# A PE transpose of slots moved ahead of the first expert, and one group's search steps placed one position later

**Trace summary.** One profiled execution on the slowest core, in us unless ns is written; L12 is line 12 of the kernel. 1 busy time (PEld: TensorE's weight loads), 2 busy tenths in 40 slices (PEclk: granted clock), 3 DMA queues, 4 the chain that ended last, 5 costly groups with the idle time before them and its releaser, 6 DMA issues. The chain is left out here.

```text
span 2090.0 us, 31211 instructions
## 1 busy us (share of the span) xinstructions
PE 1741.2 (83%) x11293; PEld 1329.0 (64%) x11293; DVE 1389.6 (66%) x3309; ACT 876.3 (42%) x1573; POOL 831.9 (40%) x870
## 2 busy tenths in 40 slices
PE   7878999799979996884347999999999730997998
PEld 4456776577757775663236877777887500885776
DVE  4556896688767886772887787878531157457774
ACT  1222443244324441441645564646576343115553
POOL 1210454225522453255001545454588566004544
PEclk8868998799989997995568999999999965998999
DMA  4000011101111111022422657566667460541111
GB/s 144 20 23 20 22 62 35 61 11 53 53 40 34 33 43 33 23 65 75 124 39 59 173 148 181 147 172 154 181 173 183 90 193 22 162 142 36 42 50 61
DMA packets 237636, 176.68 MB, mean 85 GB/s; under 512 B 81212, under 2 KB 231716, under 8 KB 237356
## 3 DMA queue, kind: packets, MB, share of 16 engines
q1 hardware_dynamic: 208968, 145.00, 23.6%
q0 software_dynamic: 18432, 27.54, 6.2%
q10 hardware_dynamic: 10084, 2.15, 0.5%
HBM read 133.39 MB, written 41.26 MB: 84 GB/s over the span
## 5 line engine op out<-in xcount | busy, mean ns | idle before, releaser
L1403 PE MATMUL ps<-late,w 128*128 128x256 f32 x1536 | 360.4, 385 | 2.9 <-ACT late L1571 2.9
L1403 PEld LDWEIGHTS ps<-late,w 128*128 128x128 f32 x1536 | 285.1, 192 | 39.5 <-ACT late L1571 5.3
L1298 POOL DMA_INDIRECT acc<-late,token_index x96 | 166.7, 1736 | 232.5 <-DVE late L1738 206.9
L579 POOL TENSOR_TENSOR numerators<-numerators,eps_kv_sum 128x272 f32<-128x272 f32 x64 | 48.7, 761 | 416.2 <-DVE numerators L1011 415.6
L1571 ACT ACTIVATE late<-ps,b_columns 128x256 f32<-128x256 f32 x384 | 158.7, 471 | 123.5 <-PE ps L1403 122.9
L1289 POOL DMA_INDIRECT gathered<-hrow,token_index x96 | 100.7, 1049 | 123.1 <-DMA token_index<-idx_dram 94.5
L949 DVE TENSOR_REDUCE key_max<-ps 128x8 f32<-128x512 f32 x128 | 82.3, 684 | 92.8 <-PE ps L700 92.6
L1738 DVE TENSOR_SCALAR late<-ps,gathered,inverse_sums 128x256 f32<-128x256 f32 x96 | 47.7, 538 | 133.0 <-PE ps L1427 128.4
L766 PEld LDWEIGHTS ps<-kv_blocks,query_featuresT 128*128 128x128 f32 x1024 | 122.9, 197 | 1.2 <-issue 1.0
L766 PE MATMUL ps<-kv_blocks,query_featuresT 128*128 128x34 f32 x1024 | 123.3, 277 | 0.0
L861 ACT ACTIVATE query_featuresT<-ps 128x512 f32<-128x512 f32 x128 | 75.4, 589 | 79.1 <-PE ps L756 79.1
(11 more groups left out here) (333 smaller groups left out, 4203.0 us busy)
## 6 DMA issues: line engine op xcount, KB each, us to landing
w<-in_L_ffn_W_dram SPq DMA_DIRECT2D x48, 1024.0 KB, 6.2
toeplitz_reversed<-kernel_dram SPq DMA_DIRECT2D x32, 512.0 KB, 3.9
w<-in_L_ffn_W_dram SPq DMA_DIRECT2D x48, 256.0 KB, 7.0
x_tiles<-in_L_attn_query_dram SPq DMA_DIRECT2D x16, 512.0 KB, 4.2
x_again<-in_L_attn_query_dram SPq DMA_DIRECT2D x16, 512.0 KB, 4.0
acc<-x_again SPq DMA_DIRECT2D x16, 512.0 KB, 2.9
hrow<-expert_in SPq DMA_DIRECT2D x16, 512.0 KB, 2.9
x_all<-acc SPq DMA_DIRECT2D x16, 512.0 KB, 8.3
```

The costliest lines, as they stand in the source:

```text
L1298: pool.indirect_dma_start(out=acc, out_offset=bass.IndirectOffsetOnAxis(idx[:, e // EG % 2, e % EG, t:t + 1], 0), in_=y[:, e % 3, t, :], i ...
L1403: m = pe.matmul(ps[HID[n % 3]][:, j % 2 * CAP:(j % 2 + 1) * CAP], w1[:, e % NW, j // 2 * KH + k, j % 2 * P:j % 2 * P + P], xgT[:, e % 2, k ...
```

**Timings so far.**

| what | before |
|---|---|
| median of 3 runs | 2103.74 us (2103.74 to 2106.94) |
| the profiled execution's own time | 2091.82 us |
| its span | 2090.0 us |
| mean granted TensorE clock | 0.889 |
| PE busy | 1741.2 us (83%) |
| DVE busy | 1389.6 us (66%) |
| ACT busy | 876.3 us (42%) |
| POOL busy | 831.9 us (40%) |

**Task.**

```python
# x: 8192 tokens x 256; E = 48 experts, cap = 256 tokens for each
logits = xf @ Wr.T
vals, idx = jax.lax.top_k(logits.T, cap)
w = jax.nn.softmax(vals, axis=-1)
xg = xf[idx]
h = gelu(einsum('ecd,esdm->ecsm', xg, W1) + b1[:, None])
y = einsum('ecsm,esmk->ecsk', h, W2) + b2[:, None]
y = y.reshape(E, cap, D) * w[..., None]
out = zeros_like(xf).at[idx.reshape(-1)].add(y.reshape(-1, D))
```

**Modification.**

`turn_slots(1)`, the PE transposes of group 1's slots, moves from behind the second of expert 0's `hidden` products to right behind `turn(0)`, ahead of the loop. `sum_exp(1)` moves from behind product 5 to behind product 4. A new function `place` gives the number of a search step: for group 2 (experts 0 to 7) it is one less than before, so that the first place of expert 0 holds no step and each later step stands one place later; for groups 3 to 5 it is as before. PE, ACT and DVE all use it.

```diff
+        def place(e, n):
+            return 3 * (e % EG) + n - (1 if e < EG else 0)
...
             # PE
             def search_step(e, n):
                 g = search(e)
-                if g is None or e >= EX:
+                if g is None or e >= EX or n < 0:
                     return
...
             turn(0)
+            turn_slots(1)
             for e in range(EX + 2):
                 if e + 1 < EX:
                     turn(e + 1)
                 if e < EX:
                     for j in range(SK):
                         hidden(e, j)
-                        if e == 0 and j == 1:
-                            turn_slots(1)
-                        if e == 0 and j == 5:
+                        if e == 0 and j == 4:
                             sum_exp(1)
                         if j in (2, 6):
-                            search_step(e, 3 * (e % EG) + j // 4)
+                            search_step(e, place(e, j // 4))
...
                 if e < EX:
-                    search_step(e, 3 * (e % EG) + 2)
+                    search_step(e, place(e, 2))
...
             # ACT
-                if search(e) is not None and n < CUTS:
+                if search(e) is not None and 0 <= n < CUTS:
...
-                        search_step(e, 3 * (e % EG) + n // 2)
+                        search_step(e, place(e, n // 2))
...
-                search_step(e, 3 * (e % EG) + 2)
+                search_step(e, place(e, 2))
...
             # DVE
-                if g is None:
+                if g is None or n < 0:
...
-                n = 3 * (e % EG)
...
-                search_step(e, n)
+                search_step(e, place(e, 0))
...
-                search_step(e, n + 1)
+                search_step(e, place(e, 1))
...
-                search_step(e, n + 2)
+                search_step(e, place(e, 2))
```

**Outcome.** New time over old: 0.9959, so close to no change.

The change makes the kernel faster by about 0.4%: the median of 16 runs is 2092.89 us (2084.97 to 2102.96), against 2103.72 us for the kernel before (16 runs beside them, 2093.82 to 2106.94). The ratio is 0.9959 with a 95% interval from 0.9943 to 0.9975, that is 5.3 to 12.0 us less, 8.6 us in the middle. The two medians alone are 10.8 us apart; what follows goes by the ratio and its interval.

The account below looks back on a forecast made before the run. PE was taken to set the pace in expert 0, held up by waiting for DVE. Idle time of 7.1 + 1.3 + 1.7 us falling to about 2 + 1.7 gave 6.4 us less: 2097.3 us, range 2091.5 to 2102.5.

Parts of the forecast that it names:

- The sum: PE's idle time in expert 0: 7.1 + 1.3 + 1.7 us before, about 2 + 1.7 after, so 6.4 us less.
- The early start of DVE: In expert 0, PE turns group 1's slots once ready, so DVE's digits and sums start about 4.5 us sooner.
- The wait that stays: At the first count's new place in expert 0, PE still waits 1 to 2.5 us.
- The third sum: Its wait of 1.72 us leaves expert 0 for expert 1, where it may cost about half of that.
- No slack behind: Behind expert 0, PE is busy 417.73 of 428.00 us at full clock, so the gain cannot vanish in slack.
- The feared 0.5 us for each of the later steps: Group 2's 23 later steps meet a busier DVE, costing PE 11 us: 2108 us; slower by over 0.2%: chance 0.06.
- the slow products: In expert 0, 12 matmuls took 5.00 us; at that rate the 16 before the later count take up to 6.7 us.

**Why the prediction was right, and which of its terms were off.**

The main cause is a wait of PE in the first expert. PE asked for the first count of the third group's search behind the third product of expert 0, and DVE could not have it, since PE itself had turned the second group's slots too late. The change turns them ahead of the experts and asks for the count four products later. PE's waits in expert 0 were 7.08 + 1.32 + 1.72 = 10.12 us and are 2.04 + 1.72 = 3.76 us after the change, 6.36 us less. In two traces of each kernel, from the index list of the first group to the turn of the last expert's rows, the mean falls from 548.8 to 542.6 us, by 6.2 us (4.7 and 7.7 us in the two pairs). The timed runs have 8.6 us less, between 5.3 and 12.0.

**The sum.** The prediction had 6.4 us less and 2097.3 us as the time. The size fits the traces' waits and lies within the interval; the measured median, 2092.89 us, is lower but within the range of 2091.5 to 2102.5 us. The 2.4 us between the traces' mean and the middle of the interval were not located. They are less than its half width, and the same code ahead of the experts ended anywhere between 1086 and 1104 us in the traces. Nor do they lie behind the experts: there the two traces of the change took 1.4 us more in the mean, so that only 4.8 us were left at PE's last group of matmuls.

**The early start of DVE.** It was to begin on the turned slots about 4.5 us sooner. Counted from the index list it was 4.0 us in the traces whose rows landed early, and 6.1 us in those that landed late, where DVE had waited 7.43 us for the slots. PE was to turn the slots as soon as they were ready; in one trace that meant a wait of 0.98 us for them, which the prediction did not count, and the first product began 0.4 us later than before. With the slots turned early alone the wait for the first count was still 3.58 us, and with the later places alone PE waited 1.73 us for the sum of the exponentials and 2.61 us for the count. In the traces each part alone takes about 4.5 us off the time to the last expert, the early turn where the whole change takes 4.7 and the later places where it takes 7.7. Alone, their timed ratios were 0.9989 (0.9967 to 1.0011) and 0.9992 (0.9968 to 1.0015), and either interval holds 4.5 us as well as nothing; how they share the timed gain is open. In the waits they do not add up, as both shorten the same one: 3.50 and 3.96 us alone, 6.36 us together.

**The wait that stays.** 1 to 2.5 us were expected to remain because DVE reads the sum of the exponentials before it starts the third group's keys. It was 2.04 and 1.95 us in the two traces, and for that reason: with the first count put ahead of that reading, PE did not wait for it at all, and the kernel took 0.9946 (0.9922 to 0.9971) of the time before.

**The third sum.** The sum of the third count, which moves from expert 0 to expert 1, was to cost half of its 1.72 us there. The prediction named this 0.9 us and then left it out of its 6.4. The omission did no harm: in experts 1 and 2 PE shows no wait.

**No slack behind.** This held up to the last expert. From the turn of expert 3's rows to the last expert's it took 498.9 us before and 499.0 us after. The feared 0.5 us for each of the later steps is 0.13 us in all.

**What the sum left out.** The prediction counted idle time alone. It did read the slow products, but only to say how far away the later place lies, and it had no term for what a wait does to the clock. Of TensorE's two levels the half was granted right behind the 7.08 us wait: a mean of 0.54 of full speed over the next 5.3 us, in which 12 products took 5.00 us. With 7.07 us of other products put into that wait those 12 took 2.84 us, the clock was at 1.00, and the stretch from the first product to the turn of expert 3's rows was 2.95 us shorter than in a trace of the kernel before, though nothing was asked or done earlier. The Trainium skill, "TensorE: Matmul & The Clock Gate", section "What's actually happening", has it that the default state is throttled and that activity releases the throttle; the filled wait agrees with that, 2.84 against 5.00 us.

By these runs, as an estimate, the change should have gained over 2 us on top of its 6.4. It gave about all of that back: behind its own waits of 2.04 and 1.72 us the clock was 0.51 for 9.01 us in one trace, reaching into expert 1, whose first 12 products took 4.35 us where expert 2's took 2.76 us. In the other trace the half clock was shorter, and they took 3.56 us. Outside PE's waits the stretch took 25.35 and 26.97 us before, 26.44 and 25.56 us after, nearly the same in the mean. So it is luck that a sum of waits alone came out near the mean of the traces: two terms that it did not have cancelled. These differences outside the waits are also most of why one pair of traces lies 1.6 us below the 6.36 us and the other 1.3 us above.

**What to carry to other kernels.**

When an in-order engine waits for a result that hangs on its own earlier work, look for that work in its own program: a transpose of 0.60 us, placed behind a load and two products, held up DVE by 4 to 6 us, and through DVE the same engine by 7. Move the producing step forward and the asking step back, and expect the two to share one wait rather than to add.
- The gathered rows of expert 0 landed either 9.6 or 10.5 to 10.6 us after the index list, in three and in five traces, with the same code up to there.
